# 16-head int8 attention: three of eight probability copies on VectorE, bias and row normalisation on GpSimd, tile output in three steps

## What was changed

Of every eight copies of transposed probabilities VectorE makes three (units 1, 4 and 7) and ScalarE five, where they made four each. The normalised rows of batches 1 to 3 are computed by GpSimd instead of VectorE, one batch ahead. GpSimd adds the output bias to the residual before the output arrives, and VectorE no longer adds it to the output. The output of a tile, which VectorE did in one step (scale, bias, residual, moments), is spread over three steps: scale, add to the residual, moments. GpSimd's query biases, row work and weight quantisation are put in another order, the first half of the quantisation four units earlier.

```diff
--- before.py
+++ after.py
@@ -1835,6 +1835,9 @@
     return tasks
 
 
+VECTOR_COPIES = (1, 4, 7)
+
+
 def int8_attention(nc, w, resid, semaphores, shared_in):
 
     with ExitStack() as ctx:
@@ -1879,15 +1882,15 @@
         setup, pads_ready, wsize_ready, winv_ready, wround_ready, w16_ready, wT_psum, wT_ready, diag_ready, wrow_psum, wrow_ready = (
             sem(n) for n in ("setup", "pads_ready", "wsize_ready", "winv_ready", "wround_ready", "w16_ready",
                              "wT_psum", "wT_ready", "diag_ready", "wrow_psum", "wrow_ready"))
-        dve_chain = sem("dve_chain")
+        dve_chain, xn_ready, bo_added = sem("dve_chain"), sem("xn_ready"), sem("bo_added")
         ctx_loaded = [sem("ctx_even"), sem("ctx_odd")]
         (k_psum, k_taken, v_psum, v_taken, xinv_ready, x_rounded, x16_ready, x_psum, x_taken, q_psum, q_taken, q_ready,
-         turn_psum, turn_taken, scores_ready, max_ready, probs_ready, probsT_psum, even_taken, odd_taken, av_done, oT_taken,
+         turn_psum, turn_taken, scores_ready, max_ready, probs_ready, probsT_psum, act_copied, dve_copied, av_done, oT_taken,
          o_psum, o_taken, oinv_ready, o_rounded, o16_ready, back_psum, back_taken, y_psum, y_taken, y_added) = (
             sem(n) for n in (
                 "k_psum", "k_taken", "v_psum", "v_taken", "xinv_ready", "x_rounded", "x16_ready", "x_psum", "x_taken", "q_psum",
                 "q_taken", "q_ready", "turn_psum", "turn_taken", "scores_ready", "max_ready", "probs_ready", "probsT_psum",
-                "even_taken", "odd_taken", "av_done", "oT_taken", "o_psum", "o_taken", "oinv_ready", "o_rounded", "o16_ready",
+                "act_copied", "dve_copied", "av_done", "oT_taken", "o_psum", "o_taken", "oinv_ready", "o_rounded", "o16_ready",
                 "back_psum", "back_taken", "y_psum", "y_taken", "y_added"))
         mv = shared_in["moments"]
         rstd, ln_ready, ln_vector, ln_scalar = layernorm_stats(nc, sb, sem, mv)
@@ -1915,6 +1918,14 @@
 
             return u // U, u // H2 % TB, u % H2 // HG, u % HG
 
+        def by_vector(u):
+            return u % 8 in VECTOR_COPIES
+
+        def copies(u):
+
+            n = sum(by_vector(i) for i in range(u + 1))
+            return u + 1 - n, n
+
         def head(g, i):
             return g % NK * 2 * HG + 2 * i + g // NK
 
@@ -1952,7 +1963,10 @@
 
             def rows(b, j):
                 t = b * TB + j
-                link(nc.vector.tensor_scalar(xn[:, j, :], resid[:, t, :], mv[:, t, 0:1], rstd[:, t:t + 1], ALU.subtract, ALU.mult))
+                if b:
+                    dve.wait_ge(xn_ready, t - TB + 1)
+                else:
+                    link(nc.vector.tensor_scalar(xn[:, j, :], resid[:, t, :], mv[:, t, 0:1], rstd[:, t:t + 1], ALU.subtract, ALU.mult))
                 row_scales(xn[:, j], row["xmax"][:, t:t + 1], row["xs"][:, t:t + 1], row["xinv"][:, t:t + 1], xinv_ready)
 
             def clip_rows(b, j):
@@ -1984,7 +1998,7 @@
                 dve.wait_ge(probsT_psum, u + 1)
                 if u >= 2 * HG:
                     dve.wait_ge(av_done, u // HG - 1)
-                nc.vector.tensor_copy(probsT[:, u % (2 * HG)].rearrange("p k q -> p (k q)"), ps_t[:, u % 2]).then_inc(odd_taken, 1)
+                nc.vector.tensor_copy(probsT[:, u % (2 * HG)].rearrange("p k q -> p (k q)"), ps_t[:, u % 2]).then_inc(dve_copied, 1)
 
             def take_output(b, j):
                 t = b * TB + j
@@ -2008,10 +2022,13 @@
                 t = b * TB + j
                 dve.wait_ge(y_psum, t + 1)
                 nc.vector.scalar_tensor_tensor(y[:], ps_m[:, 0:D], row["os"][:, t:t + 1], wrow[:, 1], ALU.mult, ALU.mult).then_inc(y_taken, 1)
+
+            def add_rows(t):
                 dve.wait_ge(y_taken, t + 1)
-                link(nc.vector.tensor_tensor(y[:], y[:], bo[:], ALU.add))
-                dve.wait_ge(dve_chain, chain[0])
+                dve.wait_ge(bo_added, t + 1)
                 nc.vector.tensor_tensor(resid[:, t, :], y[:], resid[:, t, :], ALU.add).then_inc(y_added, 1)
+
+            def moments(t):
                 dve.wait_ge(y_added, t + 1)
                 take_moments(dve, t)
 
@@ -2048,12 +2065,12 @@
             take_queries(0)
             dve.wait_ge(pads_ready, 2)
             take_values(0, 1)
-            for s in range(UT + 12):
+            for s in range(UT + 14):
                 b, at = s // U, s % U
                 kind, tb, a = tasks.get(s - 1, (None, 0, 0))
                 if s < UT:
                     maximum(s)
-                if s >= 2 and s % 2 and s - 2 < UT:
+                if s >= 2 and s - 2 < UT and by_vector(s - 2):
                     take_probs(s - 2)
                 if kind == "v":
                     take_values(tb, a)
@@ -2063,6 +2080,10 @@
                     take_output(tb, a)
                 if kind == "y":
                     add_output(tb, a)
+                for before, step in ((2, add_rows), (3, moments)):
+                    earlier = tasks.get(s - before, (None, 0, 0))
+                    if earlier[0] == "y":
+                        step(earlier[1] * TB + earlier[2])
                 if kind == "sum":
                     ahead.mean(dve, sums)
                 if 0 < b < B and at in VECTOR_AT:
@@ -2094,15 +2115,39 @@
                     pool.wait_ge(max_ready, since + n - lo)
                     ahead.quantise(pool, n)
 
+            def rows(b):
+                for j in range(TB):
+                    t = b * TB + j
+                    if t == TB:
+                        pool.wait_ge(ln_ready, 1)
+                    pool.wait_ge(x16_ready, t - TB + 1)
+                    nc.gpsimd.tensor_scalar(xn[:, j, :], resid[:, t, :], mv[:, t, 0:1], rstd[:, t:t + 1], ALU.subtract, ALU.mult).then_inc(xn_ready, 1)
+
+            def add_bo(b):
+                for j in range(TB):
+                    t = b * TB + j
+                    if b:
+                        pool.wait_ge(xn_ready, t - TB + 1)
+                    else:
+                        pool.wait_ge(x16_ready, t + 1)
+                    nc.gpsimd.tensor_tensor(resid[:, t, :], resid[:, t, :], bo[:], ALU.add).then_inc(bo_added, 1)
+
             half = 9 * PIECES // 2
-            for b in range(3):
-                add_biases(b)
-            ahead.row_gpsimd(pool, 0)
-            quantise(0, half, 54)
-            add_biases(3)
-            ahead.row_gpsimd(pool, 1)
-            quantise(half, 2 * half, 88)
-            ahead.row_gpsimd(pool, 2)
+            add_biases(0)
+            pool.wait_ge(w_loaded, w_count)
+            for b in range(B):
+                if b + 1 < B:
+                    pool.wait_ge(max_ready, b * U + 4)
+                    rows(b + 1)
+                add_bo(b)
+                if b + 1 < B:
+                    add_biases(b + 1)
+                if b:
+                    ahead.row_gpsimd(pool, b - 1)
+                if b == 1:
+                    quantise(0, half, 50)
+                if b == 2:
+                    quantise(half, 2 * half, 88)
 
         @block.scalar
         def _(act):
@@ -2141,7 +2186,7 @@
                 act.wait_ge(probsT_psum, u + 1)
                 if u >= 2 * HG:
                     act.wait_ge(av_done, u // HG - 1)
-                nc.scalar.copy(probsT[:, u % (2 * HG)].rearrange("p k q -> p (k q)"), ps_t[:, u % 2]).then_inc(even_taken, 1)
+                nc.scalar.copy(probsT[:, u % (2 * HG)].rearrange("p k q -> p (k q)"), ps_t[:, u % 2]).then_inc(act_copied, 1)
 
             def take_heads(t):
                 act.wait_ge(av_done, NG * (t + 1))
@@ -2181,7 +2226,7 @@
                 kind, tb, a = tasks.get(s - 1, (None, 0, 0))
                 if s < UT:
                     exponent(s)
-                if s >= 2 and s % 2 == 0 and s - 2 < UT:
+                if s >= 2 and s - 2 < UT and not by_vector(s - 2):
                     take_probs(s - 2)
                 if s % 3 == 0 and 2 <= s // 3 < 2 + 3 * PIECES:
                     ahead.size(act, s // 3 - 2)
@@ -2259,15 +2304,15 @@
             def transpose_probs(u):
                 pe.wait_ge(probs_ready, u + 1)
                 if u >= 2:
-                    pe.wait_ge(even_taken if u % 2 == 0 else odd_taken, u // 2)
+                    pe.wait_ge(dve_copied if by_vector(u - 2) else act_copied, copies(u - 2)[by_vector(u - 2)])
                 for k in range(KM):
                     last = nc.tensor.transpose(ps_t[:, u % 2, k * P:(k + 1) * P], probs[:, u % 3, k * P:(k + 1) * P], ident[:])
                 last.then_inc(probsT_psum, 1)
 
             def weighted_values(n):
                 b, j, g, _ = unit(n * HG)
-                pe.wait_ge(even_taken, 2 * (n + 1))
-                pe.wait_ge(odd_taken, 2 * (n + 1))
+                for copied, most in zip((act_copied, dve_copied), copies((n + 1) * HG - 1)):
+                    pe.wait_ge(copied, most)
                 pe.wait_ge(v_taken, 2 * (b + 1))
                 if g == 0 and n:
```

## The computation

```python
def _dyn_quant(x):
    s = jnp.maximum(jnp.max(jnp.abs(x), axis=-1, keepdims=True) / 127.0, EPS)
    q = jnp.clip(jnp.round(x / s), -127.0, 127.0)
    return (q, s)

def _w8a8_linear(x, w, b):
    qx, sx = _dyn_quant(x)
    qw, sw = _quant_weight(w)
    y = jnp.einsum('bnc,oc->bno', qx, qw) * (sx * sw[:, 0])
    return y + b

q = _w8a8_linear(x, wq, bq).reshape(B, N, H, D).transpose(0, 2, 1, 3)
k = (cond @ wk.T + bk).reshape(B, L, H, D).transpose(0, 2, 1, 3)
v = (cond @ wv.T + bv).reshape(B, L, H, D).transpose(0, 2, 1, 3)
scores = jnp.einsum('bhnd,bhld->bhnl', q, k) * inv_sqrt_d + mask[:, None]
attn = jax.nn.softmax(scores, axis=-1)
o = jnp.einsum('bhnl,bhld->bhnd', attn, v).transpose(0, 2, 1, 3).reshape(B, N, C)
# the sublayer: x = x + _w8a8_linear(o, wo, bo), with x normalised ahead of it
x = x + _L2_xattn_ref(_layernorm(x), ctx_2048, mask, ...)
```

## Where the time went without the edit

| | |
|---|---|
| median of 3 runs | 1977.59 us (1976.38 to 1979.03) |
| the profiled execution | 1976.78 us, its span 1975.0 us |
| busy over the span | PE 91%, PEld 62%, DVE 60%, ACT 40%, POOL 15% |
| the sublayer, 1000 to 1200 us into the span: PE busy | 163.4 of 200 us |
| the same, DVE busy | 154.7 of 200 us |
| the same, ACT busy | 131.5 of 200 us |
| the same, POOL busy | 46.8 of 200 us |
| the same, granted TensorE clock in stretches of 50 us | 1.00, 0.97, 0.97, 0.93 |

### One profiled run, no edit

How to read it: one execution, slowest core, us unless ns; L and a number is a source line. 1 busy time by engine, 2 the same in 40 slices (tenths; PEclk the granted TensorE clock), 3 DMA queues, 4 the chain that set the end, 5 groups by cost and what they waited for, 6 DMA issues and landing times. The chain is left out here.

```text
span 1975.0 us, 28694 instructions
## 1 busy us (share of the span) xinstructions
PE 1796.7 (91%) x10260; PEld 1230.2 (62%) x10260; DVE 1185.7 (60%) x2571; ACT 786.9 (40%) x1639; POOL 290.2 (15%) x308
## 2 busy tenths in 40 slices
PE   5899999999999999998688877599999999998998
PEld 3455556875885885785445554456757667576555
DVE  4533257657657665666777775876575665754422
ACT  2211154445336335434577565444343343432110
POOL 1022221003023022111101340800000000000212
PEclk9899999999999999999899998899999999998999
DMA  6043020000000000002200002130000000000210
GB/s 248 19 143 138 28 76 1 1 11 1 1 1 12 1 1 0 1 1 97 76 1 12 2 1 104 58 121 1 1 11 1 11 1 1 1 1 0 60 47 33
DMA packets 21771, 65.61 MB, mean 33 GB/s; under 512 B 2960, under 2 KB 6000, under 8 KB 19200
## 3 DMA queue, kind: packets, MB, share of 16 engines
q1 hardware_dynamic: 21632, 63.79, 9.1%
HBM read 62.43 MB, written 1.34 MB: 32 GB/s over the span
## 5 line engine op out<-in xcount | busy, mean ns | idle before, releaser
L702 ACT ACTIVATE l1x_probs<-l1x_ps_s,l1x_small 128x640 f32<-128x640 f32 (+1 forms) x128 | 119.9, 937 | 273.2 <-DVE l1x_small L541 273.2
L810 PE MATMUL l1x_ps_o<-l1x_v,l1x_probsT 128*128 128x128 f32 x1408 | 178.0, 275 | 0.0
L539 DVE TENSOR_REDUCE l1x_small<-l1x_ps_s 128x1 f32<-128x640 f32 (+1 forms) x128 | 114.0, 891 | 104.1 <-PE l1x_ps_s L787 103.8
L702 ACT ACTIVATE l3x_probs<-l3x_masked,l3x_small 128x512 f32<-128x512 f32 x128 | 92.5, 723 | 197.5 <-DVE l3x_small L546 197.5
L810 PEld LDWEIGHTS l1x_ps_o<-l1x_v,l1x_probsT 128*128 128x128 f32 x1408 | 167.4, 192 | 1.4 <-issue 1.4
L810 PE MATMUL l3x_ps_o<-l3x_v,l3x_probsT 128*128 128x128 f32 x1024 | 136.0, 276 | 0.0
L546 DVE CUSTOM_DVE_ANT_0 l3x_masked<-l3x_ps_s,weights 128x512 f32<-128x512 f32 x128 | 88.2, 691 | 79.1 <-PE l3x_ps_s L784 79.1
L784 PE MATMUL l1x_ps_s<-l1x_kT,l1x_qT 128*128 128x512 f32 x256 | 134.6, 608 | 0.0
L784 PE MATMUL l3x_ps_s<-l3x_kT,l3x_qT 128*128 128x512 f32 x256 | 131.0, 593 | 0.0
L810 PEld LDWEIGHTS l3x_ps_o<-l3x_v,l3x_probsT 128*128 128x128 f32 x1024 | 124.5, 192 | 1.6 <-issue 1.4
L1203 PE MATMUL l0f_ps_u<-l0f_xnT,weights 128*128 128x512 f32 (+1 forms) x272 | 124.0, 601 | 0.0
(11 more groups left out here) (414 smaller groups left out, 3532.8 us busy)
## 6 DMA issues: line engine op xcount, KB each, us to landing
l0f_gate<-l0f_gate_rows SPq DMA_DIRECT2D x32, 256.0 KB
weights<-in_ctxT SPq DMA_DIRECT2D x10, 512.0 KB, 4.1
weights<-in_l0f_d SPq DMA_DIRECT2D x1, 2176.0 KB, 23.6
weights<-in_l0f_g SPq DMA_DIRECT2D x1, 2112.0 KB, 15.4
weights<-in_l0f_u SPq DMA_DIRECT2D x1, 2112.0 KB, 19.9
l0x_ctxT<-in_ctxT SPq DMA_DIRECT2D x4, 512.0 KB, 9.0
l0x_ctx<-in_ctx SPq DMA_DIRECT2D x4, 512.0 KB, 9.7
weights<-in_l1x_wq SPq DMA_DIRECT2D x1, 2048.0 KB, 8.0
```

Source lines behind the costliest of these rows:

```text
L539: c = link(nc.vector.tensor_reduce(negmax[:, u:u + 1], ps_s[:, u % 2, 0:keys(j)], AX_X, ALU.max, negate=True))
L702: nc.scalar.activation(probs[:, u % 2, 0:keys(j)], src, ACT.Exp, bias=negmax[:, u:u + 1], scale=query_rs(u) if rope else -1.0, accum_out=r ...
L810: last = nc.tensor.matmul(ps_o[:, h, :], probsT[:, u % 2, k, :], v[:, k, g * HD:(g + 1) * HD], start=(k == 0), stop=(k == n - 1))
```

## Forecast, written ahead of the run

No engine was taken as full: a latency loop (scores, maximum, exponential, transpose, copy) bounds the sublayer, stretched by VectorE's extra tasks. 8 + 1.5 + 5 - 4 = 10.5 us less gave 1967.1 us, predicted as 1967, between 1956 and 1977.

## On the chip

New time over old: 0.9973, so close to no change.

The changed kernel takes 1972.6 us (median of 15 runs, 1967.47 to 1975.38) against 1977.47 us of the kernel before (15 runs, 1974.32 to 1980.29). The ratio is 0.9973, with a 95% interval from 0.9966 to 0.9981: 5.3 us less, half of the 10.5 us that were forecast. The profiled execution took 1972.0 us, its span 1970.2 us.

A forecast was written before the change was run, and what follows sets the result against it.

The forecast's parts named there:

- ScalarE's extra copies cost 4 us: Loop steps where VectorE isn't late: ScalarE's 16 added copies, unit 3 now behind unit 5's exponential, lengthen the loop 4 us.
- VectorE's relief brings 5: VectorE loses 16 copies of 0.69 us, 11 us; half lie where it is the late engine, gaining 5 us.
- a tile's output is worth 1.0 us, 8 us in all: Output in three steps without bias: next maximum 1.5 us earlier, part given back; 1.0 us for each of 8 tiles.
- the rows are worth 1.5 us: Six normalisations of 0.41 us leave steps that VectorE sets; about 1.5 us of their 2.5 come off.

## Afterwards

### Why the prediction was right in its direction and twice too large

**The outcome and its cause.** The change makes the kernel 5.3 us faster (0.9973), where 10.5 us were forecast; a second comparison gave 7.3 us (0.9963). It is the sum of a gain of about 14 us and a loss of about 9 us. With everything but the new division of the copies the kernel took 1962.3 us, ratio 0.9927, 14.4 us less than before. With the new division alone it took 1985.3 us, ratio 1.0041, 8.1 us more. Of the gain, 10.9 us are the bias and the row normalisation moved to GpSimd, with GpSimd's other work in its new order (1966.7 us with that alone, ratio 0.9945). The other 3.6 us are the output in three steps; the intervals of these two ratios overlap, but the loop, the time from the first maximum to that of unit 124, is shorter by 4.9 us too.

**That ScalarE's extra copies cost 4 us and VectorE's relief brings 5: this step failed.** Measured, the two together cost 8 to 9 us of the kernel's time, of which the traces show 6 to 7 us in this sublayer (252.0 us for 246.0 with the copies alone changed, 237.5 for 230.7 with everything else changed too), and the relief brought nothing. The mechanism of the cost was named rightly: unit 3 is copied behind the exponential of unit 5 instead of beside it. In the timeline of the changed kernel, TensorE and then ScalarE around unit 20 (start, us, instruction, idle before and its releaser):

```profile
1026.10 0.63 PE L2309 MATMUL l2x_ps_t<-ident,l2x_probs 128*128 128x128 f32 x4 [0.68 <-ACT l2x_probsT L2189]
1027.20 0.63 PE L2309 MATMUL l2x_ps_t<-ident,l2x_probs 128*128 128x128 f32 x4 [0.47 <-ACT l2x_probsT L2189]
```

```profile
1024.77 0.72 ACT L2183 ACTIVATE l2x_probs<-l2x_masked,l2x_negmax 128x512 f32<-128x512 f32 x1 [1.56 <-DVE l2x_negmax L1994]
1025.39 0.56 ACT L2189 COPY l2x_probsT<-l2x_ps_t 128x512 f32<-128x512 f32 x1
1025.86 0.72 ACT L2183 ACTIVATE l2x_probs<-l2x_masked,l2x_negmax 128x512 f32<-128x512 f32 x1
1026.48 0.57 ACT L2189 COPY l2x_probsT<-l2x_ps_t 128x512 f32<-128x512 f32 x1
```

and TensorE at the same units of the kernel before:

```profile
1023.93 1.19 PE L2264 MATMUL l2x_ps_t<-ident,l2x_probs 128*128 128x128 f32 x8 [0.68 <-ACT l2x_probsT L2144]
```

In the kernel before the transposes of units 20 and 21 ran as one block. Now the second needs the bank that holds unit 19, which ScalarE takes only after the exponential of unit 21, and TensorE stands another 0.47 us. The stretch from unit 20 to 24 grew from 6.00 to 6.52 us. The size was missed because it was taken off by half for stretches in which VectorE would be late. None were spared: with the copies alone changed, the units around the fixed tasks of VectorE kept their lengths (7.10, 7.26 and 8.29 us before, 7.10, 7.25 and 8.29 after), and those from unit 8k+4 in which the clock didn't fall got 0.45 to 0.54 us longer, or 0.19 and 0.14 us in the ones from units 100 and 116.

The relief came to nothing because of where it lay. VectorE gave up units 3 and 5 of eight and took unit 4, that is copies in its steps 5, 7 and 6. The normalised rows and the outputs fall in its steps 0, 1 and 3 of eight, and there it still copies units 7 and 1 as before. Step 5 has a task too in every other eight, the normalisation of a tile's heads, but the stretch from unit 20, which holds one, grew like the others, and so did the one from unit 28, where a copy of the values falls in step 7 (7.32 to 7.86 us). With unit 3 given back to VectorE and unit 4 to ScalarE, three copies of eight as in the change, the kernel took 1964.2 us, ratio 0.9936, 7.3 us less than the changed one.

**That a tile's output is worth 1.0 us, 8 us in all: right.** The two parts of it, measured in the loop: the bias 0.46 us for each of seven tiles (the stretch from unit 24 took 7.26 us, and 6.80 with only bias and rows moved), the spread over three steps 0.45 to 0.74 us more (3.6 us), 6.9 us in all. The rest of the 1.5 us by which the next maximum comes sooner is given back, as the prediction said. The timeline of VectorE in the changed kernel, at the tile whose output held the maximum back from 1119.01 to 1120.51 us before:

```profile
1118.08 0.48 DVE L2024 SCALAR_TENSOR_TENSOR l2x_y<-l2x_ps_m,l2x_small,l2x_wrow 128x256 f32<-128x256 f32 x1
1118.91 0.69 DVE L1994 CUSTOM_DVE_ANT_0 l2x_masked<-l2x_ps_s,weights 128x512 f32<-128x512 f32 x1 [0.35 <-PE l2x_ps_s L2301]
1119.53 0.08 DVE L1994 DVE_READ_ACCUMULATOR2_ANT l2x_negmax<- 128x1 f32 x1
1119.53 0.42 DVE L2029 TENSOR_TENSOR resid<-l2x_y,resid 128x256 f32<-128x256 f32 x1
```

The maximum stands right behind the scaling now, and even waits 0.35 us for its scores: VectorE isn't late there any more, and by this row what more could be saved on it there would buy nothing. The Trainium skill says in "Perfetto Trace Analysis", section "Optimizing Scalar/DVE Operations", that engines that aren't saturated but cause bubbles on others may gain from instructions broken up; here it was a block of instructions, not one, and the gain was the 0.45 to 0.74 us for each tile.

**That the rows are worth 1.5 us: too low.** The stretch from unit 8, which holds two row tiles and no output, went from 7.10 to 6.21 us. That is 0.89 us, the whole of the two operations of 0.41 us and a little more. In the other two batches rows and an output share a stretch, and with only bias and rows moved the one from unit 40 went from 8.29 to 6.93 us, about the sum of 0.89 and the bias's 0.46: 2.7 us in all, an estimate.

**A term that the sum left out: the clock.** In the loop of the kernel before, the granted clock fell four times to 1.2 GHz, and each of the stretches from units 60, 76, 92 and 108 is 1.4 to 1.6 us longer than at 2.4 GHz in the kernel with the old copies and the rest of the change (8.76 and 7.32, 7.25 and 5.81, 8.89 and 7.32, 6.97 and 5.61), 5.8 us in all. Ahead of the second fall TensorE had finished its transposes at 1120.29 us (1119.20 and 1.09) and then stood for 2.29 us, to 1122.58, behind the output block; the clock fell about 1 us after it had gone on. The windows of the kernel before around it (length, busy us and instructions of TensorE, its weight loads, VectorE, ScalarE and GpSimd, granted clock, DMA share, GB/s):

```profile
1112.22:1120.51 8.29, 5.84 (x68) 3.82 (x68) 7.94 (x25) 4.98 (x9) 0.00 (x0) 1.00 0.01 3
1120.29:1122.58 2.29, 0.00 (x1) 0.03 (x1) 2.25 (x9) 1.34 (x3) 0.00 (x0) 1.00 0.00 0
1122.58:1123.50 0.92, 0.92 (x8) 0.78 (x8) 0.92 (x5) 0.65 (x2) 0.00 (x0) 1.00 0.00 0
1123.50:1124.50 1.00, 1.00 (x19) 0.62 (x21) 1.00 (x3) 1.00 (x3) 0.00 (x0) 0.53 0.00 0
```

The Trainium skill, "TensorE: Matmul & The Clock Gate", Part 1, says that a clock gate follows how busy TensorE has lately been and holds it at half rate when it is idle; the falls behind the output steps agree with it. In the loops of all eight traces there are nine falls, four of them in the kernel before. Each came at most 0.3 us before and 1.6 us after TensorE went on from a standstill of 1.57 to 2.29 us. Not every such standstill brought one: the kernel before stood 2.17 us up to 1066.41 us at full clock. In the four traces with the output in three steps the longest standstill in the loop is 1.12 us, and there is no fall. So shorter standstills go with fewer falls; that each fall is caused by the output block was not tried by itself.

**The whole.** In the loop, with the 5.8 us of the clock taken out of the kernel before and 1.4 us out of the one with GpSimd's part alone, the parts are: bias and rows 6.3 us less (205.3 to 199.0), three steps 3.5 us less (to 195.5), the copies 6.8 us more (to 202.3), and the clock 5.8 us less. The sum of 8.8 us is what the loop shows (211.13 to 202.26), and the sublayer from its first matmul to that of the next took 245.95 us before and 237.53 and 237.50 us in the two traces of the changed kernel. The median shows 5.3 us. The missing 3 us or so lie outside the sublayer, where all else took 1729.0 us before and 1732.7 and 1732.2 us changed; in the traces of the experiments it took 1728.0 to 1732.4 us, with the same code. Identical code differs by as much between two executions of one kernel: the feed-forward sublayer behind it took 82.27 and 84.86 us in the two traces of the changed kernel, at a mean granted clock of 0.87 and 0.81, and the later attention 515.24 and 510.97 us. So few traces can't tell whether the 3 us are chance or a cost of the change elsewhere. So the direction came out as forecast although three terms were off: the rows, and the clock, which was left out, gave more than was put down, and the copies took more than that. That the time still fell within 1956 to 1977 us is in part luck: without the clock's 5.8 us, which no step of the forecast had seen, it would have been about 1978 us, an estimate.

### What to carry to other kernels

Work taken off an engine is worth something only in the steps in which that engine is late: list its steps with their fixed tasks first, and move the items that share those steps. Here the bias and the row normalisation sat in such steps (10.9 us gained for 12.2 us of work on GpSimd, which had the time; about 4.4 us of it through three falls of the clock fewer), and the copies did not. Two copies in a row on the engine that also makes the exponentials cost 0.5 us in each turn when they stand in the first two steps after new scores, where the next transposes wait for both; three in a row elsewhere, units 4, 5 and 6, cost 2.4 us in the whole loop (197.88 against 195.48).

### What the hardware showed that was not expected

GpSimd takes 1222 ns for the normalisation of 128 x 256 numbers that VectorE did in 408 ns, and 636 ns for the addition of the bias that took VectorE 426 ns; no engine waited for either in the changed kernel, as both are done well ahead of their use. VectorE was not slowed by it: its maxima took 686 ns on average before and 687 ns after, 688 ns in the eight that ran beside GpSimd's new operations. The clock's falls are the other thing: each cost 1.4 to 1.6 us in a loop in which TensorE is busy about four fifths of the time, and in two executions of one kernel they came at other places outside the loop but at none in it.
